# An attention item of 64 queries of two heads, and weight loads in four transfers

## The chip, the cores and the metric

The kernel runs on the 8 cores of one Trainium2 chip. The four batches are spread two cores to a batch; a core owns 1024 of the 2048 rows of its batch. The metric is the device time of the slowest core, in microseconds. Engines are called PE (TensorE), DVE (VectorE), ACT (ScalarE), POOL (GpSimd) and SP (SyncE).

## The reference

One block of a network on x of shape (4, 2048, 4096), float32:

```
xn  = layernorm(x)
q   = (xn @ Wq)  as 32 heads of 128;   k, v = xn @ Wkv, 128 each, shared by all heads
s   = q k^T / sqrt(128) + slope[h] * (key - query),  only keys <= query
att = softmax(s) v
out = x + att @ Wo + xn @ ((w_q - 128) * scales)^T        (scales: one per block of 32 inputs)
```

Wq, Wo and w_q are 4096 x 4096; w_q comes as int32 and is turned into weights in the kernel.

## The kernel before

Each core works in bfloat16 with its own 1024 query columns; keys and values are built for all 2048 rows of the batch on both cores of a pair. The rows of a batch are eight regions (index j) of 256 rows, each of four chunks of 64. A core owns two chunks of every region (`OWN`): chunks 0 and 3, or 1 and 2. With both cores owning one early and one late chunk, the causal work is the same on both.

**Normalisation and K, V (about the first 220 us).** Sixteen tiles of 128 rows are loaded by SP into three buffers (`xblk`, L404), a tile only when POOL has normed the one that stood there. DVE takes the statistics (L517 to L530), ACT the root, POOL norms (`normed`, L471), PE transposes (L745), ACT copies out (L676), PE multiplies by Wkv (L768). Between tiles PE does the Q products of heads 0 to 5 (`Q_FILL`). POOL issues the loads of Wq tiles (`wq_load`, L464) between its norms, after tile 2 for heads 0 and 1 and after tile 3 for head 2; Q of head 0, first half, is the product that PE makes after tile 3's transposes.

**Attention (to about 951 us).** There are 256 items (h, j), head by head, in the order j = 4, 3, 5, 2, 6, 1, 7, 0. An item is 128 queries of one head, the two own chunks of region j, against 256(j+1) keys. Each engine goes through steps g, one item a step. PE makes the scores (`scores`, L812) in chunks of up to 1024 keys into two PSUM buffers; DVE adds the bias and takes the row minimum (`row_min`, L592: Q is scaled by 1/slope, `rel` holds key - query and -1e30 above the diagonal, and the slope is a constant of the instruction); ACT takes the exponential and row sum (`exps`, L691). The probabilities are transposed into `pt`: for j below 6 by a DMA transpose on SP's queue (L428), for j = 6 and 7 (and all of head 31) by PE, four steps later (`p_transposes`, L830) with ACT's copy (L703). PE then multiplies by V (`by_v`, L858) in two halves, high regions first, and DVE multiplies the result by the reciprocals of the row sums (`av_evict`, L574). The reciprocals of a head (L600) are first written to memory by SP (rows<-rc, L415) and read back spread over all partitions (rcb<-rows, L420). SP's queue is in order: these two stand behind the head's transposes, which in turn wait until `pt` is free.

To fill PE, the Q products of heads 6 to 31 (`q_matmul`, L729) are spread evenly over the first `QSTEPS` = 245 steps, and after them `FILL`, the first block of the output stage: 62 matmuls over the steps to 255 and 64 over the last seven. `plan_banks` gives the PSUM banks to these products and to the transposes in the order in which they come. A Wq tile is loaded when the head two before is done.

**Output (from about 951 us).** For 32 blocks of 128 output features PE makes 64 matmuls by Wo (`o_matmul`, L867) and 64 by the scale-and-offset weights (`f_matmul`, L863), each 128 x 512; DVE turns the next block's int32 values into weights (L633) and adds x (L642). POOL issues a load of 1 MB for each tile of `wit` and `wot` (L490 to L510), SP the x blocks and the results.

## Time and profile before

| | us |
|---|---|
| runs shown: lowest, median, highest of 3 | 1820.28, 1825.54, 1827.1 |
| profiled execution, its own time | 1816.81 |
| its span (slowest core, core 4) | 1815.3 |
| spans of the eight cores | 1791.2 to 1815.3 |

The rows of the trace are of core 4 and count from the start of its span. "Busy" is the time in which an engine executes; PE's weight loads are their own line, PEld. A queue's "issue" is short and its landing comes later. Matmuls overlap, so a mean time of one is longer than the distance between two starts; the distances are read from timelines and from the chain.

### The profile page before, as it was taken

Reading aid. Unit: us, or ns where it says so; the run is one execution under the profiler, and the core shown is the slowest. Engines: PE = TensorE matmul, PEld = TensorE weight load, DVE = VectorE, ACT = ScalarE, POOL = GpSimd, SP = SyncE. Lnnn points to the kernel's source line nnn. Section 1 sums busy time; section 2 is a strip of 40 time slices with the busy share of each in tenths; the row PEclk is TensorE's granted clock in tenths of the full one; section 3 lists DMA queues with packets and bytes.
Section 4 is the critical chain, followed back from the end, with each engine's and each line's share of the span. In section 5 each row is a group of like instructions: output and inputs, shape, how many; then the busy total and the mean of one; then the engine's idle time right before and its main releaser. Section 6 shows DMA issues by size and latency. Waiting matters only on the chain.

```text
span 1815.3 us, 25923 instructions; the slowest of 8 cores (1791.2 to 1815.3 us)
## 1 busy us (share of the span) xinstructions
PE 1735.8 (96%) x9594; PEld 869.6 (48%) x9594; DVE 762.2 (42%) x1271; ACT 525.1 (29%) x742; POOL 112.6 (6%) x118
## 2 busy tenths in 40 slices
PE   2799999999999989999979999999999999999998
PEld 2566644554555545544444444444444444444444
DVE  3565266666666657666724122122121221221210
ACT  1343266666666656666630000000000000000000
POOL 2342100000000000000000000000000000000000
PEclk9899999999999999999999999999999999999999
DMA  9966267766777676677669456466465464564520
GB/s 252 243 238 181 68 120 131 131 128 123 138 132 141 108 122 134 122 132 136 132 120 185 96 123 129 95 133 121 95 140 112 101 142 101 112 135 97 122 70 24
DMA packets 212330, 234.32 MB, mean 129 GB/s; under 512 B 181232, under 2 KB 185328, under 8 KB 197616
## 3 DMA queue, kind: packets, MB, share of 16 engines
q0 software_dynamic: 14112, 102.80, 33.1%
q1 hardware_dynamic: 198096, 129.86, 29.0%
q8 instruction: 80, 1.31, 0.3%
q14 instruction: 42, 0.34, 0.1%
HBM read 275.84 MB, written 16.91 MB: 161 GB/s over the span
## 4 chain that ended last, share of the span: by engine, by line
PE 82%; DMA 10%; SPq 4%; issue 1%; DVE 1%; ACT 1%; POOL 1%; DVEq 0%; ACTq 0%; POOLq 0%
PE psE L867 24%; PE psE L863 24%; PE psR L729 15%; PE psA L858 6%; PE psS L812 5%; SPq L428 3%; DMA rcb<-rows 3%; DMA rows<-rc 3%; PE psQ L729 2%; PE psV L729 2%; PE psKV L768 2%; PE psP L830 2%; DMA xblk<-x 2%; DMA wqs<-wq 1%; PE psT L745 1%
## 5 line engine op out<-in xcount | busy, mean ns | idle before, releaser
L867 PE MATMUL psE<-qat,wot 128*128 128x512 bf16 x2048 | 448.9, 379 | 0.0
L863 PE MATMUL psE<-xnt,wit 128*128 128x512 bf16 x2048 | 448.7, 379 | 0.0
L729 PE MATMUL psR<-xnt,wqs 128*128 128x512 bf16 x1664 | 402.7, 379 | 0.4 <-ACT qat L660 0.4
L691 ACT ACTIVATE pb<-sb,mx 128x1280 bf16<-128x1280 f32 (+7 forms) x256 | 320.8, 1253 | 238.1 <-DVE mx L592 229.0
L592 DVE CUSTOM_DVE_ANT_0 sb<-psS,rel_s 128x1024 f32<-128x1024 f32 (+3 forms) x256 | 261.5, 1021 | 171.8 <-PE psS L812 117.7
L867 PEld LDWEIGHTS psE<-qat,wot 128*128 128x128 bf16 x2048 | 200.3, 98 | 240.4 <-issue 0.6
L863 PEld LDWEIGHTS psE<-xnt,wit 128*128 128x128 bf16 x2048 | 200.1, 98 | 239.5
L633 DVE SCALAR_TENSOR_TENSOR wit<-wit,sct 128x4096 bf16<-128x4096 bf16 x31 | 137.1, 4425 | 240.9 <-DMA wit<-wqi 240.9
L642 DVE TENSOR_TENSOR xo<-psE,xo 128x512 f32<-128x512 f32 x64 | 41.2, 686 | 440.7 <-PE psE L863 440.7
L729 PEld LDWEIGHTS psR<-xnt,wqs 128*128 128x128 bf16 x1664 | 154.4, 98 | 147.8 <-issue 1.0
L812 PE MATMUL psS<-kt,qat 128*128 128x512 bf16 (+1 forms) x640 | 167.4, 358 | 2.2 <-DVE mx L592 1.8
L858 PE MATMUL psA<-pt,vt 128*128 128x512 bf16 (+7 forms) x768 | 135.4, 327 | 24.3 <-DVE qat L574 19.2
L703 ACT COPY pt<-psP 128x1024 bf16<-128x1024 bf16 (+4 forms) x136 | 126.3, 931 | 14.9 <-PE psP L830 12.1
L858 PEld LDWEIGHTS psA<-pt,vt 128*128 128x128 bf16 x768 | 73.5, 99 | 100.5 <-issue 40.8
L592 DVE CUSTOM_DVE_ANT_0 sb<-psS,rel_s,mx 128x256 f32<-128x256 f32 (+3 forms) x128 | 113.2, 884 | 15.0
L812 PEld LDWEIGHTS psS<-kt,qat 128*128 128x128 bf16 x640 | 61.4, 98 | 84.2 <-issue 16.2
L517 DVE BATCH_NORM_STATS2 lnst<-xblk 128x6 f32<-128x512 f32 x128 | 77.5, 678 | 24.8 <-DMA xblk<-x 24.4
L574 DVE TENSOR_TENSOR qat<-psA,rcb 128x512 bf16<-128x512 f32 x64 | 68.7, 1074 | 36.0 <-DMA rcb<-rows 33.4
L830 PE MATMUL psP<-ident_s,pb 128*128 128x128 bf16 x1002 | 77.8, 219 | 1.3 <-ACT pt L703 1.3
L830 PEld LDWEIGHTS psP<-ident_s,pb 128*128 128x128 bf16 x1002 | 66.2, 98 | 25.8 <-issue 2.4
L745 PE MATMUL psT<-ident_s,xn_tm 128*128 128x128 bf16 x512 | 40.4, 233 | 38.6 <-POOL xn_tm L471 38.3
L471 POOL TENSOR_SCALAR xn_tm<-xblk,lnmv 128x4096 bf16<-128x4096 f32 x16 | 60.1, 3755 | 105.7 <-DVE lnmv L530 105.7
(51 smaller groups left out, 566.9 us busy)
## 6 DMA issues: line engine op xcount, KB each, us to landing
xblk<-x SPq DMA_DIRECT2D x16, 2048.0 KB, 12.7
wit<-wqi POOLq DMA_DIRECT2D x32, 1024.0 KB, 8.9
wot<-wo POOLq DMA_DIRECT2D x32, 1024.0 KB, 16.5
wqs<-wq POOLq DMA_DIRECT2D x31, 1024.0 KB, 9.2
rcb<-rows SPq DMA_DIRECT2D x32, 512.0 KB, 4.5
xo<-xT SPq DMA_DIRECT2D x32, 512.0 KB, 16.4
out<-xo SPq DMA_DIRECT2D x32, 512.0 KB, 11.3
pt<-pb SPq DMA_TRANSPOSE x186, 3.5
```

What stands on the lines that cost most here:

```text
L517: ins = e.bn_stats(lnst[:, b2 * 48 + c * 6:b2 * 48 + (c + 1) * 6], xblk[:, s * D + c * 512:s * D + (c + 1) * 512])
L574: e.tensor_tensor(qat[:, q0:q0 + 512].rearrange("p (j c) -> p j c", c=128), psA[:].rearrange("p (j c) -> p j c", c=128), bass.AP(rcb, lo * ...
L592: e.tensor_tensor_reduce(s_slice(g, a, b), psS[:, c % 2 * 1024:c % 2 * 1024 + b - a], rel[:, 2048 - n + a:2048 - n + b], -SLOPES[h], prev, ...
L633: e.scalar_tensor_tensor(w, w, 128.0, sc, ALU.subtract, ALU.mult).then_inc(dq_ok, 1)
L691: e.activation(p_slice(g, n), s_slice(g, 0, n), AF.Exp, bias=mx[:, g % 8 * 2 + k:g % 8 * 2 + k + 1], scale=-1.0, accum_out=sm[:, sum_colum ...
L703: e.copy(bass.AP(pt, c0, [[18 * 512, 128], [512, b - a], [1, 128]]), psP[:, p0:p0 + (b - a) * 128].rearrange("p (i c) -> p i c", c=128)).t ...
L729: ins = e.matmul(q_bank(i), wq_tile(h)[:, dt * 128:(dt + 1) * 128], xnt[:, dt * 1024 + qc * 512:dt * 1024 + (qc + 1) * 512], start=(dt == ...
L812: ins = e.matmul(psS[:, c % 2 * 1024 + k0 - a:c % 2 * 1024 + k1 - a], qat[:, p0:p0 + 128], kt[:, k0:k1], start=True, stop=True)
L830: ins = e.transpose(psP[:, p0:p0 + 128], p_slice(g, 256 * (j + 1))[:, kb * 128:(kb + 1) * 128], ident[:])
L858: ins = e.matmul(psA[:, o0:o0 + w], vt[:, kb * 128:(kb + 1) * 128], rhs, start=(kb == 0), stop=(kb == nkb - 1))
L863: return e.matmul(e_bank(ob, half), wit[ob % 3][:, dt * 128:(dt + 1) * 128], xnt[:, dt * 1024 + half * 512:dt * 1024 + (half + 1) * 512], ...
L867: return e.matmul(e_bank(ob, half), wot[ob % 4][:, h * 128:(h + 1) * 128], qat[:, h * 1024 + half * 512:h * 1024 + (half + 1) * 512], star ...
```

## The change

An item (h, j) is now 64 queries of each head of a pair, h and h+1 with h even: the even item takes the core's first own chunk of region j for both heads, the odd item the second. `OWN` becomes chunks 0 and 2, or 1 and 3, so the even item needs 256j + 128 keys and the odd one 256(j+1) (`keys_of`). `OTHER` and the placing of keys and values follow, so that key blocks of 128 are one own and one other chunk. Q of two heads is kept in runs of 64 columns (`head_queries`, `item_queries`, `attended`), which the products by Wo read as eight runs. The slope now differs between the upper and lower 64 partitions and comes from a tile (`slopes`). The scores of a pair wait until both heads' Q are done, so Q's products end at step 237 (`QSTEPS`), and the fillers run from there: 62 over 18 steps and 62 over the last seven; the products by Wo of heads 30 and 31 come after the last normalising copy. Every load of a Wq, Wo or w_q tile is four transfers of 1024 columns (`load_pieces`), all four on the tile's semaphore, and each wait for the tile is for all four. x, Wkv and the small loads stay as they were.

```diff
-OWN = ((0, 3), (1, 2))
-OTHER = ((2, 1), (3, 0))
+OWN = ((0, 2), (1, 3))
+OTHER = ((1, 3), (0, 2))
...
-def chunks_of(j):
-
-    n = 256 * (j + 1)
+def keys_of(h, j):
+
+    return 256 * j + 128 * (h % 2 + 1)
+
+
+def chunks_of(h, j):
+
+    n = keys_of(h, j)
     return [(0, n)] if n <= 1024 else [(0, 1024), (1024, n)]
...
-    n = 2 * j + 2
+    n = keys_of(h, j) // 128
...
+PIECES = 4
...
-QSTEPS = 245
+QSTEPS = 237
...
-        + [("f", dt, 1) for dt in range(32)] + [("o", h, 1) for h in range(NH - 1)] + [("o", NH - 2, 0)])
+        + [("f", dt, 1) for dt in range(32)] + [("o", h, 1) for h in range(NH - 2)])
...
-    own, oth = rows_of(0, OWN[half]), rows_of(0, OTHER[half])
-    key = np.concatenate([own[:64], oth[64:], oth[:64], own[64:]])
-    for r in range(8):
-        k = (r - 7) * 256 + key[None, :] - own[:, None]
-        out[:, r * 256:(r + 1) * 256] = np.where(k <= 0, k, -1e30)
+    own, oth = rows_of(0, OWN[half])[:64], rows_of(0, OTHER[half])[:64]
+    key = np.concatenate([own, oth])
+    query = np.concatenate([own, own])
+    for r in range(16):
+        k = (r - 15) * 128 + key[None, :] - query[:, None]
+        out[:, r * 128:(r + 1) * 128] = np.where(k <= 0, k, -1e30)
     return out.astype(np.float32)
...
+def build_slopes():
+
+    return np.repeat(-np.array(SLOPES, dtype=np.float32).reshape(NH // 2, 2).T, 64, axis=0)
...
+        def head_queries(h, half):
+
+            return bass.AP(qat, h // 2 * 2048 + half * 1024 + h % 2 * 64, [[NH * 1024, 128], [128, 8], [1, 64]])
+
+        def item_queries(h, j):
+
+            q0 = h // 2 * 2048 + pos_of(j) * 256 + h % 2 * 128
+            return qat[:, q0:q0 + 128]
+
+        def attended(h, lo):
+
+            q0 = h // 2 * 2048 + (0 if lo else 1024) + h % 2 * 128
+            return bass.AP(qat, q0, [[NH * 1024, 128], [256, 4], [1, 128]])
...
+            def load_pieces(dst, src, landed):
+
+                for k in range(PIECES):
+                    c = slice(k * D // PIECES, (k + 1) * D // PIECES)
+                    e.dma_start(out=dst[:, c], in_=src[:, c]).then_inc(landed, 16)
...
-                e.dma_start(out=wq_tile(h), in_=wq_d[h]).then_inc(wq_ld[wq_slot(h)], 16)
+                load_pieces(wq_tile(h), wq_d[h], wq_ld[wq_slot(h)])
...
-                lo0, hi0 = (r, r + 128) if t < 8 else (r + 128, r)
-                e.tensor_copy(vt[0:64, lo0:lo0 + 128], psKV[0:64, k0 + 128:k0 + 256])
-                e.tensor_copy(vt[64:128, hi0:hi0 + 128], psKV[64:128, k0 + 128:k0 + 256]).then_inc(ke_ok, 1)
+                p0 = 0 if t < 8 else 64
+                e.tensor_copy(vt[p0:p0 + 64, r:r + 128], psKV[0:64, k0 + 128:k0 + 256])
+                e.tensor_copy(vt[p0:p0 + 64, r + 128:r + 256], psKV[64:128, k0 + 128:k0 + 256]).then_inc(ke_ok, 1)
...
-                e.tensor_scalar(qat[:, h * 1024 + qc * 512:h * 1024 + (qc + 1) * 512], q_bank(i),
+                e.tensor_scalar(head_queries(h, qc), q_bank(i).rearrange("p (i c) -> p i c", c=64),
...
-                                       rel[:, 2048 - n + a:2048 - n + b], -SLOPES[h], prev, ALU.add, ALU.min,
+                                       rel[:, 2048 - n + a:2048 - n + b], slopes[:, h // 2:h // 2 + 1], prev,
+                                       ALU.add, ALU.min,
...
-                    e.wait_ge(wq_ld[wq_slot(h)], 16 * wq_use(h))
+                    e.wait_ge(wq_ld[wq_slot(h)], 16 * PIECES * wq_use(h))
...
-                if g % 8 == 0 and h < NH1:
-                    e.wait_ge(qa_ok, q_done(h))
-                if g % 8 == 0 and h >= NH1:
-                    e.wait_ge(qv_ok, q_done(h) - NQ1)
+                if g % 16 == 0 and h < NH1:
+                    e.wait_ge(qa_ok, max(q_done(h), q_done(h + 1)))
+                if g % 16 == 0 and h >= NH1:
+                    e.wait_ge(qv_ok, max(q_done(h), q_done(h + 1)) - NQ1)
...
-                nkb = 8 if lo else 16
+                nkb = (8 if lo else 16) - 1 + h % 2
                 for kb in range(nkb):
+                    first = (kb + 1 - h % 2) // 2
                     if lo:
-                        w = (4 - kb // 2) * 128
+                        w = (4 - first) * 128
                         rhs, o0 = pt[:, (17 - kb) * 512:(17 - kb) * 512 + w], 0
                     else:
-                        o0 = max(0, kb // 2 - 4) * 128 + (kb % 2 * 64 if kb >= 8 else 0)
+                        o0 = max(0, first - 4) * 128
...
-                                qat[:, h * 1024 + half * 512:h * 1024 + (half + 1) * 512],
+                                head_queries(h, half),
...
-                if m == NF1 + 32:
-                    e.wait_ge(ao_ok, 2 * (NH - 1))
...
-                for h in range(NH - 1 if ob == 0 else 0, NH):
+                for h in range(NH - 2 if ob == 0 else 0, NH):
```

## Rows read from the trace of the kernel before

**Rows 1.** The page, busy us (share of the span) xinstructions of each engine.
```profile
...
PE 1735.8 (96%) x9594; PEld 869.6 (48%) x9594; DVE 762.2 (42%) x1271; ACT 525.1 (29%) x742; POOL 112.6 (6%) x118
```

**Rows 2.** Chain of waits, last stage: start us, us, what.
```profile
...
1037.18 13.81 PE psE L867 x64
```

**Rows 3.** Stage windows: width, busy us by engine, PEclk, DMA share, GB/s.
```profile
...
240.00:951.00 711.00, 683.80 (x4126) 351.85 (x4125) 465.79 (x900) 444.49 (x636) 15.37 (x29) 0.99 0.70 128
```

**Rows 4.** Waits of PE: who for whom, us in total, times, longest.
```profile
...
PE psA L858 <- DVE qat L574: 19.2, 13, 7.6
PE psQ L729 <- DMA wqs<-wq: 5.2, 1, 5.2
...
PE psS L812 <- DVE mx L592: 1.8, 3, 0.9
```

**Rows 5.** Timeline of PE: start us, us, line, op, how many.
```profile
...
571.45 0.55 PE L830 MATMUL psP<-ident_s,pb 128*128 128x128 bf16 x7
571.84 1.67 PE L729 MATMUL psR<-xnt,wqs 128*128 128x512 bf16 x7
...
579.64 2.87 PE L858 MATMUL psA<-pt,vt 128*128 128x512 bf16 x16
582.34 0.60 PE L729 MATMUL psR<-xnt,wqs 128*128 128x512 bf16 x2
```

**Rows 6.** Groups by form: line, names, count | busy us, mean ns | idle.
```profile
...
L592 DVE CUSTOM_DVE_ANT_0 sb<-psS,rel_s 128x1024 f32<-128x1024 f32 x160 | 195.5, 1222 | 103.8 <-PE psS L812 80.9 <-ACT pb L691 22.4
...
L592 DVE CUSTOM_DVE_ANT_0 sb<-psS,rel_s,mx 128x1024 f32<-128x1024 f32 x32 | 41.1, 1284 | 4.6
...
L676 ACT COPY xnto<-psT 128x1024 bf16<-128x1024 bf16 x32 | 31.4, 1014 | 6.8 <-PE psT L745 6.6
L676 ACT COPY xnt<-psT 128x1024 bf16<-128x1024 bf16 x32 | 31.1, 1012 | 21.9 <-PE psT L745 21.6 <-issue 0.3
```

**Rows 7.** Stage window after the last Q product: columns as rows 3.
```profile
...
897.00:921.00 24.00, 23.70 (x161) 12.85 (x160) 15.97 (x32) 15.61 (x22) 0.00 (x0) 1.00 0.51 105
```

**Rows 8.** DMA queues, 927 to 937 us: packets, MB, share of 16 engines.
```profile
...
q0 software_dynamic: 256, 1.85, 94.7%
q1 hardware_dynamic: 144, 0.00, 1.3%
```

**Rows 9.** Chain of waits at 400 us: start us, us, what.
```profile
...
399.65 1.54 DMA rows<-rc
```

**Rows 10.** Chain of waits over the end of attention: start us, us, what.
```profile
...
926.39 10.74 DMA rows<-rc
...
937.26 10.40 DMA rcb<-rows
```

**Rows 11.** Instructions of tile rcb: issue to landing.
```profile
...
DMA to landing us min/median/max: 3.3/4.5/11.0
```

**Rows 12.** Timeline of the SP queue: start us, us, line, op, how many.
```profile
...
278.16 14.33 SPq L428 DMA_TRANSPOSE pt<-pb  x6
```

**Rows 13.** DMA queues, 18 to 36 us.
```profile
...
q0 software_dynamic: 122, 1.90, 65.6%
q1 hardware_dynamic: 130, 1.90, 30.0%
```

**Rows 14.** DMA queues, 52 to 85 us.
```profile
...
q0 software_dynamic: 348, 2.59, 50.0%
q1 hardware_dynamic: 367, 5.49, 49.8%
```

**Rows 15.** Timeline of POOL: start us, us, line, op, how many.
```profile
...
48.90 1.12 POOL L464 DMA_DIRECT2D wqs<-wq  x2
...
64.81 3.75 POOL L471 TENSOR_SCALAR xn_tm<-xblk,lnmv 128x4096 bf16<-128x4096 f32 x1 [7.40 <-DVE lnmv L530]
```

**Rows 16.** The page's DMA issues: queue, op, count, KB each, median us to landing.
```profile
...
wqs<-wq POOLq DMA_DIRECT2D x31, 1024.0 KB, 9.2
```

More of the change, by code:

```diff
@@ L103 @@
 for _h, _j in ITEMS:
-    CH0.append(CH0[-1] + len(chunks_of(_j)))
+    CH0.append(CH0[-1] + len(chunks_of(_h, _j)))
     GR0.append(GR0[-1] + len(groups_of(_h, _j)))
@@ L259, in build_nc @@
     rel_d = nc.dram_tensor("rel", [128, 2048], F32, kind="ExternalInput").ap()
+    slopes_d = nc.dram_tensor("slopes", [128, NH // 2], F32, kind="ExternalInput").ap()
     out_d = nc.dram_tensor("out", [D, 1024], F32, kind="ExternalOutput").ap()
@@ L305, in build_nc @@
         rel_ld = sem("rel_ld")
+        slopes_ld = sem("slopes_ld")
         sc_ld = [sem(f"sc_ld{i}") for i in range(3)]
@@ L382, in p_slice, with pt_blocks @@
             return pb[:, p0:p0 + n]
-        def pt_blocks(j):
-            n = 2 * j + 2
+        def pt_blocks(h, j):
+            n = keys_of(h, j) // 128
             if j >= 4:
@@ L489, in gpsimd_program @@
             e.wait_ge(q_ok, q_done(NH - 2))
[L490 removed]
+            load_pieces(wit[0], wqi_d[0], wi_ld[0])
             e.wait_ge(q_ok, q_done(NH - 1))
[L492 removed]
+            load_pieces(wot[0], wo_d[0], wo_ld[0])
             e.wait_ge(mx_ok, NCH)
[L494 removed]
+            load_pieces(wit[1], wqi_d[1], wi_ld[1])
             e.wait_ge(ex_ok, NI)
[L496 removed]
+            load_pieces(wot[1], wo_d[1], wo_ld[1])
             e.wait_ge(pt_ok, NGR)
@@ L581, in row_min @@
                 c = CH0[g] + k
-                a, b = chunks_of(j)[k]
-                n = 256 * (j + 1)
+                a, b = chunks_of(h, j)[k]
+                n = keys_of(h, j)
                 e.wait_ge(sc_ok, c + 1)
@@ L588, in row_min @@
                     e.wait_ge(rel_ld, 16)
+                    e.wait_ge(slopes_ld, 16)
                 if k == 1:
@@ L602, in dequant_part @@
             def dequant_part(k):
-                e.wait_ge(wi_ld[0], 16)
+                e.wait_ge(wi_ld[0], 16 * PIECES)
                 e.wait_ge(sc_ld[0], 16)
@@ L617, in vector_program @@
                     row_reciprocals(g // 8 - 1)
-                if g < NI and len(chunks_of(ITEMS[g][1])) == 2:
+                if g < NI and len(chunks_of(*ITEMS[g])) == 2:
                     row_min(g, 1)
@@ L682, in exps @@
                 h, j = ITEMS[g]
-                n = 256 * (j + 1)
-                k = len(chunks_of(j)) - 1
+                n = keys_of(h, j)
+                k = len(chunks_of(h, j)) - 1
                 e.wait_ge(mx_ok, CH0[g + 1])
@@ L798, in scores @@
                 h, j = ITEMS[g]
-                p0 = h * 1024 + pos_of(j) * 128
-                if g % 8 == 0 and h < NH1:
-                    e.wait_ge(qa_ok, q_done(h))
-                if g % 8 == 0 and h >= NH1:
-                    e.wait_ge(qv_ok, q_done(h) - NQ1)
+                if g % 16 == 0 and h < NH1:
+                    e.wait_ge(qa_ok, max(q_done(h), q_done(h + 1)))
+                if g % 16 == 0 and h >= NH1:
+                    e.wait_ge(qv_ok, max(q_done(h), q_done(h + 1)) - NQ1)
                 if g == 0:
                     e.wait_ge(kte_ok, NT)
-                for k, (a, b) in enumerate(chunks_of(j)):
+                for k, (a, b) in enumerate(chunks_of(h, j)):
                     c = CH0[g] + k
@@ L811, in scores @@
                         k1 = min(b, k0 + 512)
-                        ins = e.matmul(psS[:, c % 2 * 1024 + k0 - a:c % 2 * 1024 + k1 - a], qat[:, p0:p0 + 128],
+                        ins = e.matmul(psS[:, c % 2 * 1024 + k0 - a:c % 2 * 1024 + k1 - a], item_queries(h, j),
                                        kt[:, k0:k1], start=True, stop=True)
@@ L975 @@
             "rel": build_rel(half),
+            "slopes": build_slopes(),
         })
```

33 lines of the change are left out of this document (15 added, 18 removed).

## The prediction

> **What bounds the kernel now.** I read the page's busy line first, then the chain of waits, the stage windows, and last the waits of PE. PE is busy 96% of the span [rows 1], so what counts is the columns it streams and the few places where it stands still. In the last stage the chain is one unbroken row of PE: 61 pieces like that of [rows 2], 64 products in 13.81 us, 215.8 ns for 512 columns or 0.4215 ns a column. Nothing there waits for anything, so only a dearer matmul could move it. The attention stage from 240 to 951 us is nearly as full: PE is busy 683.8 of 711 us [rows 3], DVE 465.8 and ACT 444.5. PE stands 27.2 us there, 19.2 of them in front of the products by V, because DVE's normalising copy (L574) of the half before is late [rows 4]; only 1.8 us go to row minima that are late. So in attention PE's own columns set the time, and after them the way that reciprocals take through memory (rows<-rc, rcb<-rows) to L574. In the first 240 us TensorE first has to be fed; its one wait for a weight tile is 5.2 us [rows 4].
>
> The profiled execution took 1816.81 us for a span of 1815.3. The median of the runs shown is 1825.54, 8.7 us above. I make the sum on the profiled one and put the difference on the median.
>
> **The change part by part.**
>
> *Fewer columns for TensorE.* An item of an even head now has 256j+128 keys, of an odd head 256(j+1) as before. Over eight regions and 16 even heads that is 128 fewer keys 128 times: 16,384 columns less in the scores. The number of score matmuls stays 20 a head; only widths shrink. In the product by V the widths of a head add up to 2,560 + 6,400 = 8,960 columns before; after, an even head has 2,048 + 6,144 = 8,192 and an odd one 2,560 + 6,656 = 9,216, as the 64-column cuts of the diagonal are gone. That is 512 less a pair, 8,192 in all. TensorE also transposes one block less for j = 6 and 7 of each even head, 32 in all. Prices: the 16 products of a high half took 582.34 - 579.64 = 2.70 us for 6,400 columns, 0.422 ns each, so widths down to 64 go by the column; seven transposes took 571.84 - 571.45 = 0.39 us, 56 ns each [rows 5]. So 24,576 x 0.4215 = 10.4 us, and 32 x 0.056 = 1.8 us: 12.2 us less on the engine that sets the end. It counts in full where PE has no idle, which is 684 of 711 us.
>
> *DVE and ACT.* DVE's row minimum loses the same 16,384 columns. At (1222 ns)/1024 = 1.19 ns with its fixed part that is at most 19 us less. The slope becomes an operand read from a tile. The form that reads the previous minimum from a tile instead of a constant costs 1284 against 1222 ns [rows 6], 62 ns; I take that for the slope too: 384 x 62 ns = 24 us more. No gain or loss is visible above that: both hide behind PE, as DVE is busy two thirds of the stage [rows 3]. If that cover went, the difference would be 0.2 us a head. The slope tile's own load is one small transfer behind rel's, long before the first minimum.
>
> *Runs of 64 columns.* Q's copies now write runs of 64, and the 2,048 products by Wo read their moving operand in eight runs of 64. No moving operand of before has runs, so no row shows the price. The nearest that has them is ACT's copy of 1024 columns: into runs of 128 it takes 1012 ns, into one piece 1014 [rows 6]. From the other side, eight separate transposes of 128 columns cost 56 ns each, and eight starts of that kind would be 448 ns in place of 216, an absurd 475 us over 2,048. A gain is excluded, since 215.8 ns for 512 columns is already a column a cycle at 2.4 GHz. I take 0 by the copy, which is the nearest in kind.
>
> *The order of the work.* The Q products end at step 237 in place of 245, so that both heads of a pair are ready; per step they are 7.0 matmuls in place of 6.8. Then 62 fillers stretch over 18 steps (3.4 a step, before 6.2). Per head of eight steps PE then has 3.7 us of scores, 3.7 of products by V, 1.7 of transposes and 27.6 x 0.216 = 6.0 of fillers, 15.1 us. DVE in a like stretch was busy 15.97 us of 24 with ten steps [rows 7], and ACT 15.6, which is about 13 us for eight; with jitter from steps of unequal width PE will now and then stand. Between 0 and 5 us (DVE's and ACT's steps never in the way, or a seventh of 35 us); I take 2.5. Two products more stand behind the last normalising copy, 0.4 us, of which the fillers ahead hide nothing; that is inside the 2.5.
>
> *The loads in four pieces: what it does to small transfers.* A load of a weight tile is 128 packets, 8 for each of the 16 engines, and in the stretch of [rows 8] 256 of them held the engines for 94.7% of 160 engine-us, 0.59 us a packet. In that same stretch the 4 KB store of the reciprocals, which takes 1.54 us with nothing in its way [rows 9], took 10.74, and their spread took 10.40 [rows 10], against 3.3 at best [rows 11]. With pieces a packet is a quarter, 0.15 us, so a small transfer that waits for the packets ahead waits a quarter: 1.54 + 9.2/4 = 3.8 us and 3.3 + 7.1/4 = 5.1 us. The last pair then lands 12 us earlier, and the 7.6 us for which PE stood for it [rows 4] vanish; of the other 11.6 us, 12 waits of the same cause on this core, I take 5 off, since part is SP's own lateness: six transposes take 14.33 us of the SP queue before the store can go [rows 12]. They get a fourteenth shorter (39 blocks a head instead of 42), 1 us, which helps the same wait. Together -12 us; the ends are 0 (waiting goes by bytes and not by packets) and -19.
>
> The Trainium skill ("DMA: Bandwidth & Descriptors", Queues, rings and completion order) says that each DMA engine takes turns between its queues packet by packet. The trace agrees: from 18 to 36 us q0 got 122 packets at 65.6% and q1 130 at 30.0% [rows 13], equal turns at unequal sizes.
>
> *The same pieces in the first 100 us.* Equal turns cut the other way where a weight tile races with x, whose packets stay at 16 KB. Between 52 and 85 us the two had 348 and 367 packets [rows 14], 0.76 and 0.72 us each. The first Wq tile is issued at 48.90 us [rows 15] and PE waits for it 5.2 us. Its 8 packets an engine, alternating with x, take 8 x 1.48 = 11.8 us. In pieces it has 32 of 0.19 us: alternating throughout, 32 x 0.91 = 29 us, 17 later. But x runs dry: only two tiles of x can be in flight until POOL has normed tile 4, which ends at 64.81 + 3.75 = 68.6 us [rows 15]. So 16 turns with x (14.5 us) and 16 pieces alone (3 us), 17.5 us, 5.7 later. Bounds 0 and +17; I take +4, as x tiles land earlier for it, too. POOL issues eight transfers there instead of two, 6 x 0.56 = 3.4 us, just what it idled before tile 3. Later tiles have a head's time (over 20 us) from issue to use against a landing of 9.2 us [rows 16], which hides theirs.
>
> Also in the Trainium skill ("DMA: Bandwidth & Descriptors", Measured) there is a rule to batch transfers to 1 MiB or more; it would make each load dearer. What that does is the second rival.
>
> **Sum.** -12.2 - 12 + 4 + 2.5 = -17.7 us, and about 1.3 us less time at the lower clock (attention ran at a mean granted clock of 0.99 [rows 3], 7 us' worth, of which I give back what falls with the longest wait) = -19. On the profiled time 1797.6, on the median 1806.3. I say 1806.
>
> **The rivals.**
> 1. *Only the columns count.* The pieces do not shorten the small transfers (what waits is bytes, or the write's own receipt). For it: in [rows 8] the 128 packets of the store should have been through after 8 turns, 5 us, and took 10.7. Against: [rows 13]. -12.2 + 4 + 2.5 = -5.7: 1820 us, no difference to be measured.
> 2. *Each piece pays its own start and landing.* At the least landing of a transfer here, 3.3 us [rows 11], four in a row would be 13 us in place of 9.2. Where a tile is waited for that is 4 us more, on top of a first wait at its upper bound of 17: -12.2 - 6 + 4 + 17 + 2.5 = +5: 1831 us. Against it: POOL issues two loads 0.56 us apart without waiting for the first.
> 3. *Reading in runs costs TensorE.* Its place is the last stage's 2,048 products by Wo, behind which nothing hides. It decides from 19/2.048 = 9 ns a matmul, little more than one nanosecond a run. At 20 ns it is +41: 1847 us, slower. For it: no row excludes it. Against it: ACT's copies, and that the columns are still 128 contiguous bytes.
> 4. *All the stall goes.* Besides the 19.2 us the first wait does not grow, and neither do the last steps: -12.2 - 19.2 - 2 = -33: 1792 us.
>
> **How the numbers follow.** Forecast 0.55, rival 1 0.20, rival 2 0.07, rival 3 0.06, rival 4 0.12. The range of 8 in 10 goes from rival 4 (1790) to a little past rival 1 (1823). What a measurement of this kernel can tell from no change is 0.5%, 9 us: faster means below 1816.4, slower above 1834.7. Of the forecast's 0.55 I count 0.53 as faster, of rival 4 all 0.12, and of rival 1 0.08, as its time lies only 3.6 us above the bound and runs of before are 6.8 us apart: 0.73. Slower are rival 3 and a seventh of rival 2: 0.07. The rest, 0.20, is the same.
>
> **What the changed profile would show.** Columns: the last-stage pieces still 13.81 us for 64; a pair of undisturbed heads 0.75 us shorter. Pieces: rows<-rc at the end of attention near 4 us and rcb<-rows near 5, the wait of L858 for L574 below 8 us. The first tile: PE's wait for wqs near 9 us; over 15, and the turns with x are worse than I count. Last steps: PE's idle for mx L592 up from 1.8 by a few us. The prediction is wrong if the pieces of 64 products by Wo take longer than 13.9 us, or if the small transfers stay at 10 us.

## The result, and the profile after

The changed kernel takes 1830.99 us, the kernel before 1822.62 us on the same chips (medians of 20 runs each). The ratio is 1.0049, with a 95% interval of 1.0032 to 1.0066: slower by half a per cent, 9 us. (In some executions of either kernel one die runs at a lower clock and takes some per cent longer; the ratios compare only executions without that.) The forecast was 1806, 1% faster, with a range up to 1823. It has the wrong sign, and the time lies outside the range.

The profiled execution of the changed kernel took 1830.01 us. Its cores span 1803.3 to 1828.5 us, 1813.7 in the mean of the eight, against 1805.1 before: 8.6 us more. Which core is slowest differs from run to run, so from here on stages are compared as means over the eight cores, and rows are shown of core 4, as before the change.

The page's busy line of the changed kernel, slowest core, here core 2 (to be held against [rows 1], which are of core 4):
```profile
PE 1732.3 (95%) x9530; PEld 864.2 (47%) x9530; DVE 767.7 (42%) x1271; ACT 508.1 (28%) x742; POOL 265.2 (15%) x406
```
PE has 64 instructions fewer, as counted, and 3.5 us less of busy time. In the means of the eight cores it is 8.5 us less (1732.6 to 1724.1), while the products of attention alone got 13 us cheaper (below). Core 2 ran at a mean granted clock of 0.986, core 4 before at 0.993; that the rest is time at the lower clock is likely and was not worked out. POOL now has 406 instructions in place of 118, which are the issues of the pieces.

Waits of PE on core 4 of the changed kernel: who for whom, us in total, times, longest (against [rows 4]):
```profile
PE psQ L766 <- DMA wqs<-wq: 20.9, 2, 17.8
PE psA L895 <- DVE qat L609: 13.1, 13, 5.7
PE psS L848 <- DVE mx L628: 6.6, 17, 1.0
...
PE psP L866 <- ACT pt L740: 2.9, 4, 1.3
```
Three things stand here. The waits for weight tiles went from 5.2 to 20.9 us, 17.8 of them for the first tile (in the mean of the cores from 4.9 to 13.5). The wait of the products by V for the normalising copy, which should have fallen to some 7, went from 19.2 to 13.1. The wait of the scores for row minima went from 1.8 to 6.6.

The chain of waits of the same core, at the first tile, at the end of attention and in the last stage (start us, us, what):
```profile
51.11 31.50 DMA wqs<-wq
...
82.75 8.35 PE psQ L766 x32
...
933.18 7.73 DMA rows<-rc
...
941.04 11.36 DMA rcb<-rows
...
1043.32 13.81 PE psE L904 x64
```
The chain of the kernel before at the first tile, same core:
```profile
48.90 19.19 DMA wqs<-wq
...
68.22 8.63 PE psQ L729 x32
```
The first tile lands in 31.5 us and took 19.2 before; the first product that reads it starts at 82.75 in place of 68.22 us. Core 4 is the worst of the eight here: in the mean this product starts at 75.6 us, before at 66.6, 9.0 later. The store of the last reciprocals takes 7.7 us in place of 10.7, their spread 11.4 in place of 10.4 [rows 10]. In the means of the eight cores the store fell from 9.5 to 6.5 us and the spread stayed (10.0 and 10.2). The line at 1043.32 us is [rows 2] to the digit: 64 products by Wo that read Q in eight runs of 64 columns take 13.81 us.

Where the time went, by stages. The first stage ends with the first score product, attention with the last product by V. Attention is split in three: the steps with Q products, the steps in which only fillers are left up to the last scores, and the tail. Each number is the mean of eight cores, read from stage windows, with PE's idle time in brackets:

| us | first stage | attention | Q steps | filler steps | tail | output |
|---|---|---|---|---|---|---|
| before | 224.3 | 715.8 (21.1) | 664.6 (13.8) | 24.0 (0.6) | 27.2 (6.9) | 865.0 |
| changed | 235.9 | 713.0 (27.9) | 646.7 (16.1) | 41.4 (6.6) | 24.9 (5.2) | 864.9 |

So the first stage lost 11.6 us and attention gained 2.8 of the 23 us that the forecast had for it; the output stage did not move.

### The profile page after: what moved, and what is told of

Its sections match the earlier page's. It is cut to its first block, busy times and chain, and to the rows that moved or that the text cites. A ratio compares the mean times of both kernels' runs of the same rounds, so it can differ in the third digit from the quotient of the medians.

```text
span 1828.5 us, 26068 instructions; the slowest of 8 cores (1803.3 to 1828.5 us)
## 1 busy us (share of the span) xinstructions
PE 1732.3 (95%) x9530; PEld 864.2 (47%) x9530; DVE 767.7 (42%) x1271; ACT 508.1 (28%) x742; POOL 265.2 (15%) x406
## 4 chain that ended last, share of the span: by engine, by line
PE 78%; DMA 11%; SPq 5%; issue 3%; DVE 2%; ACT 1%; POOL 1%; DVEq 0%; ACTq 0%; POOLq 0%
PE psE L904 24%; PE psE L900 23%; PE psR L766 12%; PE psA L895 5%; SPq L458 4%; PE psS L848 4%; DMA rows<-rc 3%; DMA rcb<-rows 3%; PE psQ L766 2%; DMA wqs<-wq 2%; DMA xblk<-x 2%; PE psV L766 2%; PE psP L866 2%; PE psKV L805 2%; PE psT L782 1%
## 5 line engine op out<-in xcount | busy, mean ns | idle before, releaser
L728 ACT ACTIVATE pb<-sb,mx 128x1152 bf16<-128x1152 f32 (+15 forms) x256 | 307.6, 1202 | 262.4 <-DVE mx L628 251.0
L628 DVE CUSTOM_DVE_ANT_0 sb<-psS,rel_s,slopes_s 128x1024 f32<-128x1024 f32 (+7 forms) x256 | 268.3, 1048 | 169.4 <-PE psS L848 128.5
L495 POOL DMA_DIRECT2D wit<-wqi x128 | 67.9, 547 | 725.7 <-PE psE L900 509.4
L848 PE MATMUL psS<-kt,qat 128*128 128x512 bf16 (+3 forms) x640 | 161.2, 347 | 7.3 <-DVE mx L628 6.6
L895 PE MATMUL psA<-pt,vt 128*128 128x512 bf16 (+3 forms) x736 | 131.3, 329 | 26.5 <-DVE qat L609 24.7
L495 POOL DMA_DIRECT2D wqs<-wq x124 | 66.1, 548 | 600.3 <-PE psR L766 510.2
L740 ACT COPY pt<-psP 128x896 bf16<-128x896 bf16 (+4 forms) x136 | 122.8, 905 | 14.7 <-PE psP L866 13.1
L628 DVE CUSTOM_DVE_ANT_0 sb<-psS,rel_s,mx 128x128 f32<-128x128 f32 (+7 forms) x128 | 112.3, 877 | 15.8 <-DVE mx L628 0.5
## 6 DMA issues: line engine op xcount, KB each, us to landing
xo<-xT SPq DMA_DIRECT2D x32, 512.0 KB, 10.2
```

Source lines behind the costliest of these rows:

```text
L495: e.dma_start(out=dst[:, c], in_=src[:, c]).then_inc(landed, 16)
L628: e.tensor_tensor_reduce(s_slice(g, a, b), psS[:, c % 2 * 1024:c % 2 * 1024 + b - a], rel[:, 2048 - n + a:2048 - n + b], slopes[:, h // 2: ...
L728: e.activation(p_slice(g, n), s_slice(g, 0, n), AF.Exp, bias=mx[:, g % 8 * 2 + k:g % 8 * 2 + k + 1], scale=-1.0, accum_out=sm[:, sum_colum ...
L740: e.copy(bass.AP(pt, c0, [[18 * 512, 128], [512, b - a], [1, 128]]), psP[:, p0:p0 + (b - a) * 128].rearrange("p (i c) -> p i c", c=128)).t ...
L848: ins = e.matmul(psS[:, c % 2 * 1024 + k0 - a:c % 2 * 1024 + k1 - a], item_queries(h, j), kt[:, k0:k1], start=True, stop=True)
L895: ins = e.matmul(psA[:, o0:o0 + w], vt[:, kb * 128:(kb + 1) * 128], rhs, start=(kb == 0), stop=(kb == nkb - 1))
```

## The experiments

Each time is given as the ratio to the kernel before on the same chip, with its 95% interval.

**c1, the changed kernel once more.** No edit.

> The changed kernel itself, as the measure for the runs beside it. Expected 1.005 times the kernel before, with about 236 us until the first scores (before 224) and about 713 us of attention (before 716).

Measured: 1.0035 [1.0016, 1.0055]. The first stage takes 232.6 us, attention 714.5. The loss is there in each comparison. The first stage is 3.3 us shorter than in the first profile of the same kernel (235.9), and the first product starts at 72.2 us, 5.6 later than before. Each stage below is read from one execution, and a difference of 3 us in it may be no more than that.

**c2, the layout without the pieces.**
```diff
-PIECES = 4
+PIECES = 1
```


> The changed kernel with each weight tile loaded by one transfer: the new items alone. Theory A (the pieces lose their turns against x in the first stage, and the 12 us of columns are real but half eaten by the last 18 steps, where TensorE has too few fillers): the first scores come back to 224-225 us, attention loses about 12 us of columns, gets about 7 us of new idle time and keeps the long small transfers at its end: ratio to before 0.995 to 1.000. Rival B (the items in runs of 64 columns cost by themselves, the pieces nothing): ratio stays at 1.005.

Measured: 0.999 [0.9968, 1.0011]. The first stage is back at 224.5 us. Attention takes 717.0 with 31.3 idle. The layout with its order of work gains nothing measurable, and the pieces bring the whole loss. Of the 12 us of columns that the expectation had too, none is left in attention.

**c3, the pieces without the layout.**
```diff
-                e.dma_start(out=wq_tile(h), in_=wq_d[h]).then_inc(wq_ld[wq_slot(h)], 16)
+                load_pieces(wq_tile(h), wq_d[h], wq_ld[wq_slot(h)])
...
```


> The kernel before with every weight tile loaded in four transfers, nothing else. Theory A: the first scores at 235-236 us, TensorE's wait for the first Wq tiles 10 to 20 us instead of 5; in attention the longest wait for the reciprocals falls from 6 to about 3 us; ratio 1.004 to 1.007. Rival B: ratio 1.000 or less. If the small transfers really gain what the forecast gave them (12 us), ratio below 1.000 in spite of the first stage.

Measured: 1.0052 [1.003, 1.0075], from the other side the same. The first stage takes 237.6 us (+13.3), attention 713.6 (-2.2). Part of the +13.3 is clock: cores 4 and 5 were granted 0.84 from 60 us to their first scores, the others 0.94 to 0.98. Those two took 248.1 and 249.5 us; the other six 233.9 in the mean, against 224.5 for the same six before, which is +9.4. DMA queues of c3, core 4, 52 to 85 us (packets, MB, share of 16 engines), against [rows 14]:
```profile
q0 software_dynamic: 1368, 2.50, 56.2%
q1 hardware_dynamic: 370, 5.28, 46.0%
```
And the same view of the changed kernel, with its line of totals:
```profile
DMA packets 1523, 8.14 MB, mean 247 GB/s; under 512 B 160, under 2 KB 160, under 8 KB 1150
...
q1 hardware_dynamic: 420, 6.10, 51.4%
q0 software_dynamic: 1102, 2.03, 48.0%
```
In whole loads q0 and q1 had 348 and 367 packets. In pieces q0 has 2.6 to 3.7 packets for one of q1, so the turns are not equal any more. Still q0 moves fewer bytes, 2.03 MB in place of 2.59 in the changed kernel, while x moves 6.10 in place of 5.49. On this core c3 shows it for q0 only (2.50 MB, and x 5.28). The means of the eight cores show it for both: q0 2.71 MB before, 2.17 in the changed kernel and 2.43 in c3; x 5.37, 5.93 and 5.54. The race goes to x, and PE waits for the weights.

**c4, the tiles of the first stage whole** (heads 0 to 6), all later loads in pieces.
```diff
+def wq_pieces(h):
+
+    return 1 if h <= NH1 else PIECES
```


> The changed kernel with whole loads for the Wq tiles of heads 0 to 6, which race with x, and four pieces for all later ones. Theory A: first scores at 224-225 us, attention as in the changed kernel (713 us): 11 us less than the changed kernel, ratio to before 0.997 to 1.000. If it is the same as the changed kernel, the later loads are what costs.

Measured: 1.0015 [0.9989, 1.0041], first stage 225.7, attention 716.3. The first stage's loss is gone with these seven tiles. The ratio had been expected at 0.997 to 1.000 and attention at 713 us; both came out higher, and the interval leaves open whether later pieces cost a little.

**d1, the order of work alone**, in the kernel before: Q's products end eight steps earlier, so 18 steps have only fillers.
```diff
-QSTEPS = 245
+QSTEPS = 237
```


> The kernel before with its Q products ending at step 237 and 62 fillers over the next 18 steps, as in the changed kernel; items and loads as before. Theory A (attention's item pipeline over DVE and ACT has a least pace of 2.3 us a step, whatever TensorE has to do; 18 steps with too few fillers leave it idle there): about 6 us of new idle time between the last Q product and the last scores, attention about 6 us longer, ratio 1.003. Rival C (the slope operand and the new item sizes make the last steps slow): ratio 1.000, idle there as before, under 2 us.

Measured: 1.0075 [1.0043, 1.0106]. Attention takes 725.2 us, 9.4 more, and 29.8 idle in place of 21.1. The order costs almost four times what I had put on it in the prediction, and more than expected here too (6 us and 1.003). Waits of PE in d1, core 4:
```profile
PE psA L858 <- DVE qat L574: 17.3, 12, 7.3
PE psQ L729 <- DMA wqs<-wq: 6.9, 1, 6.9
PE psS L812 <- DVE mx L592: 3.9, 7, 0.9
PE psR L729 <- ACT pt L703: 3.3, 2, 2.4
PE psP L830 <- ACT pt L703: 2.9, 4, 1.3
```
The new idle time is spread over many short waits. In the means of the cores the products by V wait 2.7 us longer for the normalising copy, the scores 2.1 for minima, and the transposes 1.6 for ACT's copy.

**d2, pieces only where the small transfers of the end of attention are** (w_q tiles 1 and 2, Wo tile 1), in the new layout.
```diff
+def wi_pieces(ob):
+
+    return PIECES if ob in (1, 2) else 1
...
+def wo_pieces(ob):
+
+    return PIECES if ob == 1 else 1
```


> The changed kernel with four pieces for only the three loads that race with the last head's reciprocals (w_q tiles 1 and 2, Wo tile 1), all others whole. Theory A: first stage as with whole loads (224-225 us), the stretch after the last scores 4 us shorter than with whole loads (25 instead of 29 us): ratio 0.996 to 0.998. If pieces help small transfers nowhere: as the layout with whole loads, 0.999.

Measured: 0.9988 [0.9969, 1.0007], tail 25.9 us against 29.3 in c2. In the profiles the pieces shorten the tail by 3 us, too little for this measurement. In the means the last store takes 6.3 us in place of 10.7, and the spread behind it 11.5 in place of 10.1: the store gains and the spread does not.

**d3, Q's products end two steps later** (`QSTEPS` 239), in the layout with whole loads.

> The new items with whole loads and Q ending at step 239, two steps later. Theory A: two steps less are short of fillers, the idle time between last Q product and last scores falls from 7 to about 6 us, -1 us in all: ratio 0.998. If the pair's wait for Q then comes late, TensorE stands before step 240 and it is no faster.

Measured: 0.9999 [0.9982, 1.0016]. The filler steps have less idle (38.3 us, 3.7 idle, against 41.8 and 7.0), and the Q steps get longer by as much (650.8 against 645.9). The expectation's second case came true: on all eight cores the scores now wait once for DVE's copy of Q, 4.0 us, a wait that the other runs of this layout do not have. Behind it the granted clock fell: on core 4 it was 0.50 from 877 to 880 us and 1.00 from 883 us on.

**d4, the slope as a constant**, in the layout with whole loads; the slope of the pair's other head is left out.
```diff
-                                       rel[:, 2048 - n + a:2048 - n + b], slopes[:, h // 2:h // 2 + 1], prev,
+                                       rel[:, 2048 - n + a:2048 - n + b], -SLOPES[h], prev,
```


> The new items with whole loads and the slope given to the row minimum as a constant of the instruction; that leaves the slope of the other head of the pair out of each item. Theory A (DVE is one member of the pipeline that sets the last 18 steps): 59 ns less for each of 384 row minima, some 20 us of DVE, of which only the 18 short steps show: idle 1 to 2 us less, ratio 0.998. Rival C (the operand is what slows the new layout): the whole of the new idle time, 10 us, goes: ratio 0.993.

Measured: 0.9994 [0.9974, 1.0013], filler steps 41.9 us with 7.2 idle, as in c2. The rival's 0.993 is out, and the 1 to 2 us of idle time that I expected to go stayed. The operand does cost DVE 59 ns each (groups by form of the changed kernel: line, names, count | busy us, mean ns | idle, against [rows 6]), but DVE's pace is not what these steps wait for:
```profile
L628 DVE CUSTOM_DVE_ANT_0 sb<-psS,rel_s,slopes_s 128x1024 f32<-128x1024 f32 x144 | 184.5, 1281 | 94.2 <-PE psS L848 69.1 <-ACT pb L728 24.5
...
L628 DVE CUSTOM_DVE_ANT_0 sb<-psS,rel_s,mx 128x1024 f32<-128x1024 f32 x16 | 21.5, 1344 | 2.3
```

**e1, as many pieces, but of whole rows**, in the kernel before. The edit is shown against c3.
```diff
-                    c = slice(k * D // PIECES, (k + 1) * D // PIECES)
-                    e.dma_start(out=dst[:, c], in_=src[:, c]).then_inc(landed, 16)
+                    p = slice(k * 128 // PIECES, (k + 1) * 128 // PIECES)
+                    e.dma_start(out=dst[p, :], in_=src[p, :]).then_inc(landed, 16)
```


> The kernel before, every weight load issued as four transfers, but each of 32 whole rows instead of 128 quarter rows: as many issues, full-sized packets. Theory 'small packets': the loss of four pieces (0.5%, the first stage 224 -> 238 us in the mean of the cores) comes of packets that are a quarter as long and take turns with x's long ones; then the first stage is back at 224 to 226 us and the time within 0.1% of before, and PE waits for the first weight tiles 5 us. Rival 'issues': the six further issues on the POOL queue, which also normalises x, delay it; then the stage is 235 or longer and the ratio 1.004 to 1.006, as with quarter rows. A third, 32 rows reach fewer of the DMA engines at a time: a load then takes up to four times as long and the stage is longer than 238.

Measured: 1.0035 [1.0021, 1.005]. By the ratio the pieces cost something in whole rows too, which my theory had excluded. The first stage takes 228.8 us, which neither side had said: 4.5 more than before, and some 5 less than the six cores of c3 at the usual clock. The first product starts 2.0 us later than before, with quarter rows 5.6 to 9.0 (c1, c3 and the changed kernel). So the short packets carry most of the late start. How much the number of transfers adds there is not shown: the first stage of the kernels with whole loads lies between 224.2 and 228.9 us in their profiles (d4 the longest). DMA packets of e1, core 4, 40 to 90 us, then of the kernel before in the same stretch:
```profile
DMA packets 1252, 12.90 MB, mean 258 GB/s; under 512 B 272, under 2 KB 272, under 8 KB 272
```
```profile
DMA packets 1071, 12.65 MB, mean 253 GB/s; under 512 B 112, under 2 KB 112, under 8 KB 112
```
Of the 181 further packets 160 are under 512 B. Seven weight and x transfers were issued in this stretch before, and sixteen in e1; the small packets are 7 times 16 and 17 times 16. That is about 16 small ones for each transfer. The Trainium skill ("DMA: Bandwidth & Descriptors", Why a DMA increments its semaphore by 16 and not by 1) says that each of the up to 16 engines that take part ends its share with an ordered write to the semaphore; this trace agrees by its count. The wait for the normalising copy, 13.8 us in the mean, stayed as before (14.2), while quarter rows had brought it to 9.5 (c3). The ratio of 1.0035 is some 6 us, more than the 4.5 of the first stage; attention was 718.8 us in the profiled run, 3 longer than before. Its Q steps took 668.0 us (664.6 before), but f2, which has no pieces, has 668.3, so the profile does not show that the pieces did this.

**e2, only the first three Wq tiles in pieces**, in the kernel before.
```diff
+def wq_pieces(h):
+
+    return PIECES if h < 3 else 1
```


> The kernel before, only the first three Wq tiles in four pieces of quarter rows, all other loads whole. Theory: the whole loss of the pieces is the race of these three with x; the first stage is 236 to 238 us in the mean of the cores and the ratio 1.004 to 1.006. Rival: the loss is spread over the seven tiles of the stage (a second late tile near 148 us was seen); the stage is then 228 to 233 and the ratio 1.002.

Measured: 1.0033 [1.0016, 1.0049], first stage 230.8 us (+6.5). The stage lies in the rival's range, but the shares are not halves. The first product starts 6.2 us later than before, and the last Q product of the stage 6.5. On c3's six cores at the usual clock the delay grows from 6.5 to 9.4 us, in c1, f3 and the changed kernel from 5.6 to 8.3, from 7.7 to 10.5 and from 9.0 to 11.5. So the first three tiles carry the larger part, and the later ones some 3 us.

**e3, fillers of 128 columns in place of 512**, in the layout with whole loads; 61 fillers compute a quarter of their part of the first output block.
```diff
+                w = FW if 0 < m < NF1 else 512
```


> The new layout with whole loads; of the 62 fillers in the last 18 score steps 61 stream 128 columns instead of 512 (so most of that part of the first output block is left out). PE has 61 x 384 x 0.42 ns = 9.9 us less to do there, 34.9 -> 25.0 us. Theory 'least pace': a step takes 2.3 us because scores, minimum, exponential and transposes of one step hand over to each other, so the 18 steps still take 40 to 42 us and PE's idle there rises from 7 to 16; the total time stays within 0.1% of 0.999. Rival 'fillers in the way': PE's order puts the fillers in front of what DVE and ACT wait for, and the steps fall to 33 to 36 us; the ratio is then 0.995.

Measured: 1.0051 [1.0014, 1.0088]. Stage window over the 18 filler steps of e3, core 4 (width, then busy us of PE, PEld, DVE, ACT, POOL, granted clock, DMA share, GB/s):
```profile
871.10:914.10 43.00, 30.46 (x233) 18.28 (x234) 28.98 (x57) 28.61 (x42) 0.00 (x0) 0.88 0.50 102
```
The same steps in c2, with whole fillers:
```profile
871.70:913.10 41.40, 34.90 (x236) 17.73 (x234) 29.54 (x59) 28.77 (x44) 0.00 (x0) 1.00 0.48 103
```
PE has less to do, and the steps do not get shorter: 42.2 us in the mean of the cores against 41.8. The total did get worse than expected. The granted clock fell from 1.00 to 0.88 in this stretch, in which PE was busy 30.46 of 43.00 us, and in the tail behind it the cores show 0.83 to 0.89; my expectation had no term for that. It had PE busy 25.0 us, so 5.5 us of PE's time are clock, and the lower clock could hide a gain in the steps. Where the clock stayed at 1.00 there was none to hide. From 882.1 to 892.7 us in e3 and from 881.8 to 892.4 in c2, both at 1.00, the same exponentials follow each other, and both stretches are 10.6 us long, with PE busy 6.6 and 9.2 us. A step takes 2.3 us with narrow fillers too.

**e4, two large loads moved away from the end of attention**, in the layout with whole loads.
```diff
             e.wait_ge(ex_ok, NI)
-            load_pieces(wot[1], wo_d[1], wo_ld[1])
             e.wait_ge(pt_ok, NGR)
...
+            e.wait_ge(av_ok, 2 * NH - 1)
+            load_pieces(wot[1], wo_d[1], wo_ld[1])
             load_pieces(wit[2], wqi_d[2], wi_ld[2])
```


> The new layout with whole loads; the loads of Wo tile 1 and Wqi tile 2 are issued only once the last but one product by V is done, instead of during the end of attention. Theory 'other loads delay the last reciprocals': rows<-rc and rcb<-rows of the last head then land in 3 to 5 us instead of 7 to 11 each, the tail from the last scores to the last product by V falls from 29 to 22 us, and the ratio to before is 0.995 to 0.997. Rival 'SP's own lateness and the write's receipt': the tail stays at 27 to 30 us and the ratio at 0.999; a further loss would be Wo tile 1 landing too late for output block 1, which needs it 14 us after the last product by V.

Measured: 0.9973 [0.9957, 0.9988]. The tail is 20.8 us on every core (29.3 in c2), with 2.2 idle. In the means the last store takes 4.8 us (10.7 in c2) and the spread 5.5 (10.1). The granted clock of the tail is 1.00 on all cores, in c2 0.83 to 0.92. A new wait for Wo tile 1 takes 3.8 us of the gain in the mean (3.3 on core 4). Waits of PE in e4, core 4:
```profile
PE psA L896 <- DVE qat L610: 6.3, 12, 1.2
...
PE psE L905 <- DMA wot<-wo: 3.3, 1, 3.3
```

**f1, the same, the second load only when the first has landed.**
```diff
             load_pieces(wot[1], wo_d[1], wo_ld[1])
+            e.wait_ge(wo_ld[1], 16 * PIECES)
             load_pieces(wit[2], wqi_d[2], wi_ld[2])
```


> The new layout with whole loads; Wo tile 1 is loaded after the last but one product by V as in the run before, and Wqi tile 2 only when that has landed. Theory: e4 lost 3.8 us of its gain to the wait for Wo tile 1, because the two loads shared the engines; in turn the tile lands in 9 to 11 us and the wait is under 1 us. Output stage 869 -> 866 us, ratio 0.9945 to 0.9965. Rival: the wait moves to Wqi tile 2 (needed 28 us after the last product by V, with its dequantisation before it), ratio as e4, 0.9973.

Measured: 0.9952 [0.9936, 0.9968], 1810.58 us. This is half a per cent faster than the kernel before. Timeline of the SP queue of f1, core 4 (start us, us, line, op, how many), and its wait for Wo:
```profile
915.22 0.32 SPq L445 DMA_DIRECT2D rows<-rc  x1
920.55 0.32 SPq L450 DMA_DIRECT2D rcb<-rows  x1
```
```profile
PE psE L906 <- DMA wot<-wo: 2.3, 1, 2.3
```
From the store of the last reciprocals to the issue of their spread pass 5.3 us; before it was 10.9 (926.39 to 937.26, [rows 10]). The wait for Wo shrank to 2.3 us on this core (2.9 in the mean), not under 1. e4 and f1 were timed against the kernel before in different sets, and their intervals touch; that the load in turn is better than e4 is likely and not shown.

**f2, the same edit in the kernel before.**

> The kernel before with the same edit of the loads alone. Theory: the end of attention was held by the competing loads there too (rows 10.74 us, rcb 10.40 us); its tail falls from 27 to 21 us and the ratio is 0.996 to 0.998. As its last steps are not starved, all 5 to 6 us count. If it ends level with f1, the new layout is worth nothing even with the tail mended; the columns (-12 us) would have f1 ahead by 0.6%, the measured layout alone (0.999) by 0.1%.

Measured: 0.9992 [0.9972, 1.0012]. The tail falls from 27.2 to 20.3 us as expected, and the time hardly follows: the wait for Wo tile 1 takes 3.4 us back, and the Q steps of the profiled run were 3.7 us longer (668.3).

**f3, the same edit in the changed kernel**, whose loads stay in pieces.

> The changed kernel, all loads in four pieces, with the same edit of the loads. Theory: the pieces cost in the first stage alone (+11 us there), and with no competing loads at the end of attention their only gain is gone; so it stands 0.5 to 0.6% behind f1, at 1.000 to 1.002. Rival: pieces help small transfers in the middle of attention also (more than is seen); then it stands less than 0.3% behind f1.

Measured: 1.0019 [1.0001, 1.0036], 0.67% behind f1, on the same chip. Attention is equal (709.8 us in f3, 710.4 in f1), the first stage is 234.8 against 224.8. With the end of attention free of large loads, the pieces cost 10 us in the first stage and give nothing that shows in the time.

## Why the prediction was wrong

**Columns: right.** -12.2 us were forecast. In the groups, as means of the eight cores, before and after, the scores went from 167.1 to 160.3 us, the products by V from 133.7 to 129.0 and the transposes from 77.8 to 76.0: 13.3 less. Not all of it reached the time: c2 against d1, which have the same order of work, has 11.8 us less in these groups and an attention 8.2 us shorter, with 1.5 us more idle.

**Runs of 64 columns: right, they are free** (13.81 us for 64 products, before and after). The rival of dear runs is out. The slope operand costs 59 ns in place of the 62 taken, and is hidden (d4).

**The order of the work: mis-sized.** +2.5 was taken out of 0 to 5, and the order alone costs 9.4 us of attention (d1). The failed step is the comparison of 15.1 us of PE work with 13 us of DVE and ACT work for eight steps. That set engines' busy times against each other, and a step is not bound by one of them. The stage window of the changed kernel's filler steps, core 4, and of the tail behind them:
```profile
886.60:928.10 41.50, 34.92 (x236) 17.74 (x234) 29.49 (x59) 28.82 (x44) 0.00 (x0) 1.00 0.52 104
928.10:955.70 27.60, 19.78 (x123) 10.30 (x124) 2.55 (x5) 9.07 (x14) 6.37 (x12) 0.94 0.90 143
```
No engine is full: PE 84%, DVE 71%, ACT 69%. The 18 steps take 2.3 us each, with fillers a quarter as wide too (e3), and with or without the slope operand (d4). Eight steps are then 18.4 us, and 15.1 of PE work leaves 3.3 idle; over the 18 steps 6.6 us of idle time were measured. [rows 7] was 24.00 us for ten steps, 2.4 each, with PE busy 23.70: it showed the pace only from the side on which PE was the bound, and I read 15.97 us of DVE time as the pace of a step. The chain of waits through c2's filler steps (874 to 912 us, core 4) names what the pace is made of: time booked to no instruction ("issue", the hand-overs) 24%, products by V 21%, minima 12%, scores 9%, ACT's copies 9%, fillers 10%, DVE's normalising copies 5%, exponentials 5%, transposes 4%. So it is not only the way from scores to transposes, as my expectation for e3 had it; the products by V and their copies stand in it. Which link would shorten the step if it were cut was not tested. The other 2 or 3 us are in the tail, 29.2 us in d1 and 27.2 before.

**Pieces and small transfers: right in kind, wrong in size.** -12 us were forecast. In the means over the cores the wait for the normalising copy fell from 14.2 to 9.5 us with the pieces alone (c3), and from 15.7 (c2) to 11.8 in the layout: 4 to 5 us. Three errors are in the term. It started from 19.2 us, the wait of the slowest core, where the mean of the eight is 14.2. It took the middle of attention to wait for packets: the waits of SP for the store of the reciprocals add up to 77.0 us in whole loads and 75.3 in pieces (before and c3), and in the new layout to 82.0 and 82.7 (c2 and changed). And the rule that a waiting transfer waits by the packet does not hold. DMA queues of the changed kernel, core 4, while the last store was under way:
```profile
q0 software_dynamic: 680, 1.24, 107.1%
q1 hardware_dynamic: 144, 0.00, 2.3%
```
The 144 small packets stood 8 us beside 680 short ones, while 1.24 MB passed. The forecast had said 3.8 us for the store and 5.1 for the spread, and itself named 10 us as the mark of its failure; they took 7.73 and 11.36 (6.5 and 10.2 in the means). The spread is itself a transfer of 512 KB, and pieces did nothing for it in any run. The row that was to bear the rule, [rows 13], could not: there both queues moved 1.90 MB in about as many packets, so their packets were of equal size. What helps is that there are no large loads in flight: in e4 and f1 the tail is 8 us shorter. My first rival had this mechanism (what waits is bytes) and no slower time with it, since it took the +4 below for granted. Rival 4, in which all the stall goes, is out: in the mean 11.8 of 14.2 us stayed.

**Pieces in the first stage: the term that decided.** +4 was taken, with +17 as the bound, and +11.6 came (+8.3 and +10.5 in c1 and f3). The failed step is "x runs dry": I had reckoned 16 turns with x and then 16 pieces alone. In the trace x's queue moves 0.34 to 1.03 MB in each 4 us from 50 to 82 us on core 4, until the tile has landed; it moved more, 6.10 MB in place of 5.49, and the weights fewer [rows 14]. On core 4 the first product started 14.5 us later, against 5.7 in my working. In the mean it was 9.0, and 5.6 to 7.7 in c1, c3, e2 and f3, so the 5.7 is not far from the milder runs; taking +4 below it had no row behind it. The forecast had named a wait over 15 us as the sign that the turns are worse than counted, and it was 20.9 on core 4 (13.5 in the mean). The turns had a sign of their own: by them the whole tile needed 11.8 us in the kernel before, where its chain shows 19.2. I also sized the first tile only and let the others hide behind "a head's time"; the later tiles add some 3 us. e1 has a ratio above 1 with whole rows, where my sum had nothing; what of it stands in the first stage is not shown.

The Trainium skill ("DMA: Bandwidth & Descriptors", Measured) has the rule to batch transfers to 1 MiB or more, which my text made a rival at 0.07. The mechanism of that rival, each piece with its own start and landing, gave 1831 us, and 1831 was measured. The agreement is part chance. Its +17 for the first stage was +11.6, its -6 for the small transfers was -4 to -5, and it had the order at +2.5 where 9.4 stands. Its mechanism is not what e1 shows either: four transfers of whole rows delay the first product by 2.0 us, not by 9.0.

**The sum again, with what was measured:** columns -13.3 (or -8.2 by the length of attention), order +9.4, pieces on the small transfers -4 to -5, first stage +11.6: +3 to +9 us. Measured +8.6 in the means and +9 by the ratio.

**What stays open.** Why the gain of the late loads is 0.38% in the new layout (c2 to f1) and 0.08% in the old one (f2) though the tail shrinks by 8 and by 7 us. The kernels were timed in two sets, and the intervals are 0.2% wide to each side. Which of the links sets the 2.3 us. What whole-row pieces cost and where. And why q0 gets 2.6 to 3.7 packets a turn once they are short.

## What to carry to other kernels

- Cutting loads into pieces so that small transfers get through made the large loads lose where they raced with longer packets. Where a small transfer is urgent, move the large ones in time (e4, f1): that gave twice the effect on the tail, for a new wait of 2 to 4 us.
- Busy shares of engines do not say how short a step can become. A step that goes from engine to engine has a pace of its own, and a trace in which PE is full shows only an upper bound of it. Before work is thinned out in some steps, look for steps in the trace where no engine is full.
- Work out waits from the mean of the cores, not from the slowest core, when the mean is what a change can alter. Look at the granted clock of each core in the stage compared: two cores at 0.84 made c3's first stage look 4 us worse.

## What the runs showed of the hardware

- A matmul whose moving operand is eight runs of 64 bf16 columns streams as fast as one of 512 contiguous columns: 13.81 us for 64 of them in both kernels.
- Two queues that share the engines had as many packets each while theirs were 8 and 16 KB (348 and 367). With pieces of 2 KB it was 1102 to 420, and the bytes of the short ones still fell from 2.59 to 2.03 MB.
- Each transfer brought about 16 packets under 512 B: 112 with 7 transfers issued in the stretch, 272 with 16.
- The granted clock over the filler steps was 1.00 (2.4 GHz) with PE busy 34.90 of 41.40 us. With as many matmuls but 61 of them a quarter as wide, and PE busy 30.46 of 43.00 us, it was 0.88, a mean over stretches at 2.4 and at 1.2 GHz.
- The tail ran at a granted clock of 0.83 to 0.92 on the eight cores of c2, with 9.4 of 29.3 us idle, and at 1.00 on all of e4, with 2.2 of 20.8 idle. In d3, after 4.0 us without a matmul, the clock of core 4 was 0.50 for the next stretches (877 to 880 us) and 1.00 again from 883 us.
- With quarter-row pieces beside it a 4 KB store took 6.5 us in the mean (10.7 beside whole loads in c2, 4.8 in e4 without them), a spread of 512 KB 10.2 (10.1 and 5.5).
